# Four gated layers on one core: the offset, the unread matmuls and the first queries are moved into the attention's entry

## The diff under test

VectorE makes and adds the offset ahead of the first keys. TensorE issues the offset's matmuls and 20 unread ones once VectorE has reached the last part of the experts' tail (`tail_open`; for attention 1 once the dense layer has been added), one unread matmul after each of the first three transposes of every chunk, and, in attentions 1 and 2, the first queries and keys after the third chunk's transposes. ScalarE copies the first queries ahead of loading the Exp table. The first group has 30 unread matmuls in place of 36. Five semaphores are folded into two (left out below but for one line), which changes no wait's meaning.

```diff
 # VectorE, group(i, first)
-                        if first and l == 2:
-                            add_offset()
...
-                    if first:
-                        add_offset()
-                    else:
+                    if not first:
                         outputs(i - 1, 1)
 # VectorE, start of attention(l)
-                if l == 2:
-                    v.tensor_copy(bvs[:, :], bv2[:, 0:1].to_broadcast([P, P])).then_inc(sem("bvs_ready"), 1)
...
                 if l > 1:
                     v.wait_ge(sem("offset_mm"), l - 1)
                     own(v.tensor_scalar(offset[:, :], ps[:, 4, 0:P], gates[:, l:l + 1], None, ALU.mult), "offset_ready")
+                    add_offset()
                 keys(0)
 # VectorE, experts(l), the tail
+                if l == 1:
+                    v.tensor_copy(bvs[:, :], bv2[:, 0:1].to_broadcast([P, P])).then_inc(sem("bvs_ready"), 1)
...
                 for n in range(4):
+                    if n == 3:
+                        v.sem_inc(sem("tail_open"), 1)
                     v.wait_ge(sem(f"y_loaded{n}"), 16 * (KB[l] + TOPK[l]))
...
+            v.sem_inc(sem("tail_open"), 1)
             for l in (1, 2, 3):
 # ScalarE
+                queries(0)
                 fetch_table(ACT.Exp)
-                queries(0)
 # TensorE
                         if first:
-                            dense(3, 36)
+                            dense(3, 30)
...
                 pe.nop().then_inc(sem(f"v_mm_{l}"), 4 if l == 3 else 1)
+                pe.wait_ge(sem("tail_open"), l)
                 if l > 1:
...
                     pe.matmul(ps[:, 4, 0:P], ones[:, :], rows[:, l - 2, :], start=(l == 3), stop=True
                               ).then_inc(sem("offset_mm"), 1)
-                queries_keys(0)
+                dense(3, 20)
+
+                def entry(c):
+                    if l != 3 and c == 1:
+                        queries_keys(0)
+                norm_T(entry)
+                if l == 3:
+                    queries_keys(0)
...
             for l in (1, 2, 3):
-                norm_T()
                 attention(l)
 # e.g. a folded semaphore
-                v.wait_ge(sem("logits"), l)
+                v.wait_ge(sem("routing_mm"), 3 * l - 2)
```

More of the change, by code:

```diff
@@ L482, in _ @@
             own.wait()
-            g.sem_inc(sem("slot_constants"), 1)
+            g.sem_inc(sem("gp_prepared"), 1)
             def sum_rows():
                 g.wait_ge(sem("wsum_ready"), 1)
-                g.partition_all_reduce(wtot[:, :], wsum[:, :], P, RED.add).then_inc(sem("wtot_ready"), 1)
+                g.partition_all_reduce(wtot[:, :], wsum[:, :], P, RED.add).then_inc(sem("gp_prepared"), 1)
             sum_rows()
@@ L655, in _ @@
             v.sem_inc(sem("wsum_ready"), 1)
-            v.wait_ge(sem("wtot_ready"), 1)
+            v.wait_ge(sem("gp_prepared"), 2)
             own(v.tensor_tensor(wscale[:, :], wtot[:, :], invcount[:, :], ALU.mult))
@@ L1037, in attention @@
                 own.add(f"s_sub_{l}", 2)
-                if l == 2:
-                    v.tensor_copy(bvs[:, :], bv2[:, 0:1].to_broadcast([P, P])).then_inc(sem("bvs_ready"), 1)
-                    v.tensor_scalar(masked_bk[:, :], headmask[2][:, 0:2], bqk[:, 1:2], None, ALU.mult
-                                    ).then_inc(sem("bvs_ready"), 1)
                 if l > 1:
@@ L1118, in experts @@
                     weights = (v2, v3)
-                v.wait_ge(sem("places_mm"), l)
+                v.wait_ge(sem("routing_mm"), 3 * l - 1)
                 own(v.tensor_scalar(tiles_a[:, E:], ps[:, 5, 0:E], 1.0 / P, 63.5 / P, ALU.mult, ALU.add))
@@ L1155, in experts @@
                 if l == 1:
-                    v.wait_ge(sem("slot_constants"), 1)
+                    v.wait_ge(sem("gp_prepared"), 1)
                 own(v.tensor_tensor(hot, tile_of[:, 0:nk, :].rearrange("p k j -> p (k j)").unsqueeze(2).to_broadcast([P, m, nq]),
@@ L1216, in experts @@
                     v.sem_inc(sem("y_taken"), 2)
-                v.wait_ge(sem("slots_mm"), l)
+                v.wait_ge(sem("routing_mm"), 3 * l)
                 slot_token = slot_of[:, 0:nq]
@@ L1243, in experts @@
                 take_output(turns, TQ[l] % TURN - 1)
+                if l == 1:
+                    v.tensor_copy(bvs[:, :], bv2[:, 0:1].to_broadcast([P, P])).then_inc(sem("bvs_ready"), 1)
+                    v.tensor_scalar(masked_bk[:, :], headmask[2][:, 0:2], bqk[:, 1:2], None, ALU.mult
+                                    ).then_inc(sem("bvs_ready"), 1)
                 for n in range(4):
+                    if n == 3:
+                        v.sem_inc(sem("tail_open"), 1)
                     v.wait_ge(sem(f"y_loaded{n}"), 16 * (KB[l] + TOPK[l]))
@@ L2107, in chunk @@
                     if c == NC - 1:
-                        ins.then_inc(sem("logits"), 1)
+                        ins.then_inc(sem("routing_mm"), 1)
                 return chunk
@@ L2144, in experts @@
                     ins = pe.matmul(ps[:, 5, 0:E], onesb[:, :], ohb[:, E * j:E * j + E], start=(j == 0), stop=(j == NT - 1))
-                ins.then_inc(sem("places_mm"), 1)
+                ins.then_inc(sem("routing_mm"), 1)
                 if l == 2:
@@ L2155, in experts @@
                                             start=(j == 0 and k == 0), stop=(j == NT - 1 and k == nk - 1))
-                ins.then_inc(sem("slots_mm"), 1)
+                ins.then_inc(sem("routing_mm"), 1)
                 if l == 2:
```

## What the kernel has to compute

```python
x = x + tanh(g_xattn[l]) * xattn_l(layernorm(x), ctx)     # l = 0..3, x: (32, 64, 128), ctx: (32, 64, 96)
x = x + tanh(g_ffn[l]) * ffn_l(layernorm(x))              # l = 0 dense, l = 1..3 mixtures of experts
# attention l (1, 2, 3):
q, k, v = layernorm(x) @ Wq, ctx @ Wk, ctx @ Wv           # l = 2 with biases; 8, 16 and 16 heads
attn = softmax(q @ k.T * scale)                           # within each of the 32 sequences
out = (attn @ v) @ Wo + bo                                # l = 2, 3: bo (and bv @ Wo) is the "offset"
```

## The kernel as it stood

| what | value |
|---|---|
| median of 3 runs | 1109.13 us (1108.78 to 1119.62) |
| the profiled execution, its span | 1103.28 us, 1101.4 us |
| busy: PE, DVE, ACT, POOL | 70%, 63%, 42%, 26% |
| granted TensorE clock: 265 to 277 us, 277 to 300 us (attention 1) | 0.55, 1.00 |
| granted TensorE clock: 440 to 455 us, 463 to 475 us (attention 2) | 0.50, 1.00 |
| granted TensorE clock: 735 to 749 us, 755 to 765 us (attention 3) | 0.50, 1.00 |
| last layer norm tile written, first scores: attention 1 | 267.09 us, 272.25 us |
| the same, attention 2 | 447.61 us, 455.11 us |
| the same, attention 3 | 753.61 us, 763.65 us |
| end of the first Exp of attention 2 | 459.52 us |

### One profiled run, no edit

The page is one execution under the profiler, slowest core; times in us unless marked ns, Lnnn a source line. Parts: engine busy times, 40 slices in busy tenths (PEclk is TensorE's granted clock), DMA queues, the critical chain, the costliest instruction groups (busy, mean ns, idle before and its releaser), DMA issues.

```text
span 1101.4 us, 22975 instructions
## 1 busy us (share of the span) xinstructions
PE 769.8 (70%) x8190; PEld 641.2 (58%) x8191; DVE 692.1 (63%) x1705; ACT 458.2 (42%) x990; POOL 284.5 (26%) x328
## 2 busy tenths in 40 slices
PE   0437438026997593799969799946999997649880
PEld 0326133024776593577758799944777776649770
DVE  5866977885575534677766555656677767453334
ACT  1462627542344362365525333313343444226550
POOL 1000000000000474165540577620000000037771
PEclk9759759556999697699987799978999999759995
DMA  7400000003201014500001111144000000101114
GB/s 192 126 1 1 1 0 1 0 0 120 55 0 40 27 54 130 170 1 1 1 1 40 37 49 47 42 151 113 2 0 0 0 0 2 40 24 52 50 53 125
DMA packets 72966, 48.07 MB, mean 44 GB/s; under 512 B 19546, under 2 KB 65636, under 8 KB 72900
## 3 DMA queue, kind: packets, MB, share of 16 engines
q1 hardware_dynamic: 64484, 31.80, 10.7%
q0 software_dynamic: 6464, 13.25, 3.8%
q10 hardware_dynamic: 1952, 2.15, 0.6%
HBM read 33.74 MB, written 13.43 MB: 43 GB/s over the span
## 4 chain that ended last, share of the span: by engine, by line
PE 49%; DVE 25%; POOL 8%; issue 6%; ACT 6%; DMA 5%; ACTq 0%; DVEq 0%; POOLq 0%; SPq 0%
PE ps L2175 8%; PE ps L2189 5%; PE ps L2019 4%; PE ps L1663 4%; POOL rows_y L557 3%; PE ps L1959 3%; POOL arena L552 3%; DMA rows_y<-arena,row_out 2%; PE ps L1972 2%; PE ps L1915 2%; PE ps L1932 2%; PE ps L1675 2%; DVE x L1251 2%; DVE bst L581 2%; PE ps L1896 2%
## 5 line engine op out<-in xcount | busy, mean ns | idle before, releaser
L2175 PE MATMUL ps<-arena 128*128 128x128 f32 x1120 | 148.8, 283 | 0.7 <-ACT arena L1601 0.3
L552 POOL DMA_INDIRECT arena<-rows_x,row_in x101 | 100.2, 992 | 183.0 <-DVEq L1232 153.2
L2175 PEld LDWEIGHTS ps<-arena 128*128 128x128 f32 x1120 | 138.3, 198 | 2.2 <-issue 0.7
L2189 PE MATMUL ps<-arena 128*128 x808 | 110.9, 281 | 7.9 <-DVE arena L1200 7.7
L557 POOL DMA_INDIRECT rows_y<-arena,row_out x101 | 104.8, 1037 | 42.5 <-issue 19.6
L1663 PE MATMUL ps<-q,onesb 128*128 128x256 bf16 x523 | 79.2, 290 | 47.8 <-DVEq L889 47.8
L2189 PEld LDWEIGHTS ps<-arena 128*128 128x128 f32 x808 | 99.2, 193 | 13.6 <-issue 13.3
L1186 DVE COPY arena<-arena 128x644 f32 (+1 forms) x101 | 61.5, 609 | 64.0 <-DVE arena L1200 30.5
L1466 ACT COPY arena<-ps 128x512 f32<-128x512 f32 (+1 forms) x96 | 46.4, 515 | 109.5 <-PE ps L1959 109.5
L918 DVE TENSOR_REDUCE arena<-ps 128x8 f32<-128x512 f32 (+1 forms) x96 | 57.3, 597 | 53.9 <-PE ps L1932 35.0
L1612 ACT ACTIVATE arena<-ps,arena 128x128 f32<-128x128 f32 x248 | 70.9, 368 | 44.5 <-PE ps L2175 44.5
(11 more groups left out here) (302 smaller groups left out, 1620.8 us busy)
## 6 DMA issues: line engine op xcount, KB each, us to landing
arena<-rows_y SPq DMA_DIRECT2D x20, 256.0 KB, 4.3
arena<-in_L_ffn_w SPq DMA_DIRECT2D x2, 2048.0 KB, 9.3
arena<-in_L_ffn_w SPq DMA_DIRECT2D x16, 256.0 KB, 6.6
rows_x<-xh SPq DMA_DIRECT2D x3, 1024.0 KB, 5.0
rows_x<-zero SPq DMA_DIRECT2D x1, 2560.0 KB, 10.9
arena<-in_L_ffn_gate_proj SPq DMA_DIRECT2D x8, 256.0 KB, 4.6
arena<-in_L_ffn_up_proj SPq DMA_DIRECT2D x8, 256.0 KB, 4.7
arena<-in_L_ffn_down_proj SPq DMA_DIRECT2D x1, 2048.0 KB, 9.7
```

What stands on the lines that cost most here:

```text
L552: g.indirect_dma_start(xq[:, q % XS, :], None, rows_x, bass.IndirectOffsetOnAxis(row_in[:, q:q + 1], 0)).then_inc(sem(f"xq_loaded{q % XS}" ...
L2175: ins = pe.matmul(ps[:, 2 * m + s_ % 2, P * f:P * f + P], wst[:, s_ % 4, lo:lo + P], xqT[:, s_ % 2, :], start=True, stop=True)
L2189: ins = pe.matmul(ps[:, 4 + s_ % 2, 0:P], hT[:, s_ % 2, f, :], w2[:, P * f:P * f + P], start=(f == 0), stop=(f == NF - 1))
```

## Expected

The prediction took one chain of short steps to bound the three attention entries, with TensorE at half clock in the first two. Savings of 3.2 + 2.7 + 2.7 = 8.6 us off 1109.1 led to 1100.8 us, range 1095.5 to 1106.5.

## Timing with the edit

Run time went down by 0.95%.

The kernel after takes 1098.31 us (median of 20 runs, 1092.98 to 1105.63) against 1108.35 us for the kernel before on the same chips; the ratio is 0.9905, 95% interval 0.9882 to 0.9927. The two profiled executions differ by less, 1097.5 against 1101.4 us of span, since the one of before is among its quicker ones.

A forecast was written before the change was run, and what follows sets the result against it.

The forecast's parts named there:

- First attention: Entry of attention 1: earlier scores 1.4 us and a shorter block of unread matmuls 1.8 us, together 3.2 us saved.
- earlier first scores: Attention 1's entry: Exp table load leaves the path and queries go ahead of the norm's last slice, 1.4 us saved.
- the shorter time between the first and second scores: Attention 1's first group: 30 warm unread matmuls take 3.5 us where 36 took 5.32, counted as 1.8 us saved.
- The table load: Attention 1's entry: the 1.28 us Exp table load, moved behind the last feature copy, leaves the path.
- Second attention: Entry of attention 2: same as the first, offset's 2.29 us addition also leaves the first group; 2.7 us saved.
- the 7 us between the first Exp and it: Attention 2's first GpSimd cap: if this delay travels with the Exp, only earlier scores count, 2.7 us; otherwise less.
- Third attention: Entry of attention 3, already at full clock: moving the addition frees 2.3 us, offset's matmul ahead of queries 0.4; 2.7 us.
- The way to slower: Attention entries: clock stays low, twenty unread matmuls overrun the norm's start, those between transposes add about 2 us per entry; 1111 us.

## Looking back

### Why the prediction was right in its time, and where its steps missed

The forecast was 1100.8 us by a sum of 8.6 us (which from 1109.1 us gives 1100.5); measured were 1098.3 us and 10.0 us. The main cause of the outcome is the shorter entry of the attentions, above all of 1 and 3. The mean span of two profiles of the kernel before is 1107.2 us (1101.4 and 1113.0), the kernel after has 1097.5 us twice. Of those 9.7 us attention 1 gives 4.0 (85.48 to 81.47 us). Attention 3 gives 4.5 (mean 201.93 to 197.47), but its two values before are 199.88 and 203.97 us, so this is 2.4 or 6.5 by the profile taken. With only the offset's addition put back into the first group, attention 3 took 200.50 us, 3.0 more, and the kernel 1103.23. The other stages add up to 1.2 us.

"The block" below is the run of unread matmuls in an attention's first group, and times "after the norm" count from the first tile of its layer norm.

- **First attention, forecast 3.2 us, 4.0 measured.** 1.69 us come from earlier first scores (forecast 1.4) and 2.34 us from the shorter time between the first and second scores (forecast 1.8). Of the latter the block gives 1.87 (5.32 to 3.45 us, forecast 3.5) and the first scores 0.46, as they too ran at full clock (0.67 us instead of 1.13), which the forecast did not count. Six fewer matmuls in the block are 0.65 us of it: with 36 again attention 1 took 82.11 us.
- **The table load was read as lying on the path; it did not.** The forecast let the Exp table load leave the path in the first entry. In the kernel before the load had ended at 269.78 us, and the copy of the first queries at 270.71 us waited for TensorE. The load comes onto the path only once the queries are early. The copy started 7.92 us after the norm before and 6.24 after; with the load alone ahead of it again at 7.76, with the queries alone behind the norm again at 6.93, with both at 7.01. So moving the load with the queries left behind gives 0.08 us, and moving it with the queries early gives 1.5.
- **The terms were added as if separate, and they hang together.** The sum has earlier scores, a moved table load and a warm clock beside each other and names no condition between them. Measured, the added unread matmuls alone gained nothing (1110.19 us, ratio 1.002). All of the change without them gave 1104.14 us (0.9977), with the table load alone ahead of the copies again 1107.02 (0.9979), with the queries alone behind the norm again 1109.69 (1.0003), against 0.9905 for the whole. In attention 1 every one of these left the block at 4.84 to 5.77 us; with all three parts it took 3.45 us. Between the norm's last transposes and the first scores TensorE stood idle for 2.24 us in the kernel after and for 2.39 to 3.75 us in these four; without the added unread matmuls the queries besides ran at half clock in the middle of the norm. That these idle times bring the clock down is argued from this order alone.
- **Second attention, forecast 2.7 us.** The first cap came 2.7 us earlier after the norm (23.24 to 20.54; 3.5 us, 23.86 to 20.37, in the second profiles), and the 7 us between the first Exp and it did travel along (7.00, then 7.48). That the clock would be up in the first group as in attention 1 was wrong: TensorE waited 3.27 us for the keys and the block took 5.34 us. And the gain to the cap is not there at the end of the stage against the first profile of before: 118.45 us, and 119.86 and 119.63 after. In the kernel after the granted clock is 0.52 from 463 to 470 us, just behind the cap, where that profile has 1.00. The second profile of before has such a stretch too, 0.51 from 472 to 479 us, and takes 122.44 us, 2.6 to 2.8 more than the kernel after. So where the clock fell in both, the gain is seen, and the fall is about what hides it; this rests on these four profiles. Six more unread matmuls did not change the stage (119.88 us). What makes the clock fall there was not settled.
- **Third attention, forecast 2.7 us.** At the first row sum the addition is worth 2.32 us, as forecast (2.3); the stage lost 3.0 without the move, as the clock also fell behind it (0.57 from 774 to 778 us). But the row sum came only 1.69 us earlier (20.70 to 19.01 us after the norm), not 2.7. What failed is that the unread matmuls were taken to cost nothing here: without them the queries start 5.55 us after the norm (before 5.72) and the row sum comes at 18.09, 2.61 us earlier than before; with them the queries start at 6.46, and 0.92 us are lost again. The forecast also said that TensorE is at full clock here already; that held for one execution, and in it the first 4 us of the norm were still at 0.50. In a second profile of before the queries ran at half clock and the first row sum came 3.2 us later. The kernel after had 19.01 us both times; whether its unread matmuls prevent such a late start of the clock is not shown, as there is only one profile without them.
- **The way to slower came about in part.** It said that the unread matmuls would run at half clock, overrun the norm's start and add to the chain. The twenty took 4.02 us in attention 1 and 4.18 in attention 3, some 0.2 us each instead of 0.116, and ended before the norm began. In attention 2 they took 4.45 us, ended 0.98 us into the norm and held up its first transpose from 0.40 to 0.77 us. In attention 1 the unread matmuls between the transposes cost nothing: with the queries behind the norm the copy of the last chunk starts 4.81 us after the norm, before 4.92. In attention 3 they and the twenty cost the 0.92 us above, and not 2 us per entry.

What the forecast did not contain at all is a stage with unchanged code. With the queries behind the norm the first experts took 100.2 and 100.3 us instead of 94.5, since the clock fell in their norm's gap and TensorE's next 8 us, 7.75 of them busy, ran at 0.50. So putting the queries back costs 2.3 us in attention 1 and 5.7 us behind it. With all of the change but the added unread matmuls, and with those alone, the clock fell in that gap too but was back at 0.93 in the next 8 us, and the stage took 96.7 and 96.4 us; in the kernels before and after it fell only later. The second experts are unchanged too and took 187.7 to 190.0 us in most profiles but 182.7 to 183.0 in three: without the added unread matmuls, with the table load ahead of the copies, and with the block of 36. In the one with the table load ahead, the half-clock stretch was from 576 to 583 us; in the kernel after it was from 572 to 593 us. So some 7 us hang on when the clock falls in that stage, more than any single term of the sum. Whether this goes with the kernel or with the single execution is open: without the added unread matmuls twelve runs of one kernel fell into two groups some 7 us apart. That much is measured; why the moment of arrival decides when the clock falls is only argued. The page "TensorE: Matmul & The Clock Gate" of the Trainium skill says in Part 1 that the monitor's window is free-running and does not start with the kernel. By that rule an idle gap could count or not by where it falls; the two profiles of before, which part by 4 us in attention 3 with the same code, fit it and do not test it.

### What to carry to other kernels

Unread matmuls ahead of a stage pay only if no gap behind them lets the clock fall before the work comes: look at the time of one matmul in the block behind the gap, and shorten the gap along with them. An operation that no one waits for, such as an addition to a residual, belongs into the engine's wait ahead of the first group and not between a subtraction and a row sum, where its price was its full length (2.32 us for an instruction of 2.29). Before an instruction is counted as leaving the path, look at what the next one on its engine waited for: here that was TensorE and not the table load. Cut the span at fixed instructions and profile the old kernel twice before a stage's difference is believed.

### What the runs showed of the hardware

- The time of one and the same binary follows the granted clock: among 20 runs of the kernel after, 1092.98 us came with a mean clock of 0.861 and 1105.63 us with 0.847.
- The Exp table load on ScalarE cost what its row says and nothing behind it: with the load put ahead of the copies and the queries behind the norm it ran from 268.73 us for 1.28 us, a 0.20 us activation on the new table started at 270.02, and the copy of the queries at 270.13. The page "ScalarE: Activation LUTs" of the Trainium skill puts a switch at about 1283 ns of load and 1380 ns of drain (What ACT_TABLE_LOAD costs); the load agrees, the drain does not show in these rows.
- GpSimd's first cap of attention 2 starts 7.0 to 7.9 us after the end of the Exp that it waits for, in all eleven profiles. The first four caps then run back to back, and the fifth follows its Exp by 0.2 us (Exp's end 473.84, cap 474.03 us in the kernel before). The profile names issue or a later Exp. The cause was not tried.
